# Two constants of the list scheduler that orders a fused attention and ternary FFN kernel

### What does this kernel compute?

```python
# x: (4, 4096, 1024) f32; 16 heads of 64; hidden 4096
def attn(x):
    q, k, v = split(einsum('bse,ehd->bshd', x, qkv_w) + qkv_b)
    logits = einsum('bqhd,bkhd->bhqk', q, k) / sqrt(64)      # causal mask
    return einsum('bqhd,hde->bqe', softmax(logits) @ v, out_w) + out_b

def bitlinear(x, w, b):         # x to int8 steps by its row, w to -1, 0, 1
    return act_quant(x) @ weight_quant(w).T + b

def ffn(x):
    h = gelu(bitlinear(layernorm(x), w1, b1))    # exact gelu
    return bitlinear(layernorm(h), w2, b2)

x = layernorm(x + attn(x))
x = layernorm(x + ffn(x))
```

### What was edited?

The scheduler's assumed latency between engines goes from 0.4 to 0.6 us. The assumed cost of a change of table on ScalarE goes from 0 to 1.0 us; it lowers the priority of a step that needs another table and it delays the simulated engine. No instruction is added, removed or resized by the source; each engine may get its steps in another order, and table loads, which are inserted where two neighbours in that order need different tables, may change in number.

```diff
@@ def reorder
-        LAT = 0.4
+        LAT = 0.6
@@ def reorder
         cur_table = {}
-        TBL_COST = 0.0
+        TBL_COST = 1.0
         while len(order) < total:
```

### Where does the old version spend its time?

One profiled execution on the slowest core, in us unless ns is written; L12 is line 12 of the kernel. 1 busy time (PEld: TensorE's weight loads), 2 busy tenths in 40 slices (PEclk: granted clock), 3 DMA queues, 4 the chain that ended last, 5 costly groups with the idle time before them and its releaser, 6 DMA issues.

```text
span 2764.4 us, 31800 instructions; the slowest of 8 cores (2714.4 to 2764.4 us)
## 1 busy us (share of the span) xinstructions
PE 1782.5 (64%) x9412; PEld 680.7 (25%) x9412; DVE 970.3 (35%) x2271; ACT 1426.2 (52%) x2661; POOL 255.0 (9%) x454
## 2 busy tenths in 40 slices
PE   2999948888577776777672223375757575565756
PEld 1444422222121121222221112121222222222222
DVE  0111100000310113113236565274645556474644
ACT  0322218888388883574341223365564746555563
POOL 0000010000000000000000002121303121121303
PEclk9999869899766797888755555587989887887879
DMA  8110050000273300000104344332515142332515
GB/s 138 32 31 16 1 92 1 1 1 1 48 242 123 122 1 22 25 1 16 31 9 148 104 162 151 84 107 92 169 36 184 51 156 88 111 114 85 162 37 175
DMA packets 63005, 218.70 MB, mean 79 GB/s; under 512 B 12660, under 2 KB 12660, under 8 KB 60533
## 3 DMA queue, kind: packets, MB, share of 16 engines
q0 software_dynamic: 43040, 132.68, 17.9%
q1 hardware_dynamic: 16918, 67.21, 7.3%
q10 hardware_dynamic: 2880, 16.78, 1.8%
HBM read 227.64 MB, written 14.68 MB: 88 GB/s over the span
## 4 chain that ended last, share of the span: by engine, by line
PE 41%; ACT 15%; issue 14%; DVE 14%; DMA 13%; POOL 1%; DVEq 0%; ACTq 0%; SPq 0%; POOLq 0%
PE ps L463 9%; PE ps L1210 7%; ACT ptb L607 5%; PE ps L626 5%; PE ps L585 5%; DMA kvx<-w2spill 4%; PE ps L1462 3%; PE ps L638 3%; PE ps L676 3%; ACT ptb L604 2%; DMA wstA<-w 2%; DMA w2spill<-wstage 2%; PE ps L562 2%; DVE ternb L932 2%; DVE cvx L1358 2%
## 5 line engine op out<-in xcount | busy, mean ns | idle before, releaser
L604 ACT ACTIVATE ptb<-ps 128x512 bf16<-128x512 f32 (+7 forms) x640 | 337.9, 528 | 140.6 <-PE ps L642 108.8
L607 ACT ACTIVATE ptb<-ps 128x512 bf16<-128x512 f32 (+7 forms) x640 | 335.8, 525 | 0.0
L585 PE MATMUL ps<-QT,kvx 64*128 64x512 bf16 (+7 forms) x640 | 249.7, 390 | 128.7 <-ACT ptb L607 113.3
L1462 PE MATMUL ps<-kvx,q2t 128*128 128x512 bf16 x768 | 219.3, 415 | 88.4 <-DMA kvx<-w2spill 56.2
L626 PE MATMUL ps<-ptb,onescb 128*64 128x512 bf16 (+7 forms) x640 | 262.7, 410 | 21.0 <-DVE ptb L618 10.7
L638 PE MATMUL ps<-ptb,kvx 128*64 128x512 bf16 (+7 forms) x640 | 256.3, 400 | 25.7 <-DVE attnT L662 25.7
L630 PE MATMUL ps<-ptb,onescb 128*64 128x512 bf16 (+7 forms) x640 | 269.0, 420 | 0.0
L1210 PE MATMUL ps<-kvx,q1t 128*128 128x512 bf16 x1024 | 258.7, 398 | 9.7 <-DVE q1t L1197 6.6
L463 PE MATMUL ps<-xT,qkvw_sb 128*128 128x512 bf16 x1024 | 256.2, 408 | 6.4 <-DVE xT L453 5.9
L615 DVE TENSOR_TENSOR ptb<-ptb,dmaskb 128x64 bf16<-128x64 bf16 x256 | 49.3, 193 | 599.9 <-ACT ptb L607 598.1
L642 PE MATMUL ps<-ptb,kvx 128*64 128x512 bf16 (+7 forms) x640 | 257.4, 402 | 0.0
(11 more groups left out here) (168 smaller groups left out, 2814.6 us busy)
## 6 DMA issues: line engine op xcount, KB each, us to landing
kvx<-w2spill POOLq DMA_DIRECT2D x256, 256.0 KB, 4.3
wsbuf<-w2spill POOLq DMA_DIRECT2D x128, 256.0 KB, 4.2
wstA<-w SPq DMA_DIRECT2D x32, 512.0 KB, 5.4
wstA<-w SPq DMA_DIRECT2D x8, 2048.0 KB, 9.3
xkvbf<-xkv POOLq DMA_DIRECT2D x8, 1024.0 KB, 8.2
xres<-xq SPq DMA_DIRECT2D x16, 512.0 KB, 3.3
wbuf<-w ACTq DMA_DIRECT2D x16, 512.0 KB, 4.0
wbuf<-w SPq DMA_DIRECT2D x16, 512.0 KB, 3.8
```

Of the source, the lines that this page charges most:

```text
L585: eng.matmul(ps[sA][:, noff:512], kt_ap(kb, p, 0, 64), QT[0:64, p * 512 + noff:(p + 1) * 512], start=True, stop=True, tile_position=(0, 0))
L604: eng.activation(ptb[:, ptA + noff: ptA + 512], ps[sA][:, noff:512], AF.Exp, bias=cSH, scale=c0125)
L607: return eng.activation(ptb[:, ptB + noff: ptB + 512], ps[sB][:, noff:512], AF.Exp, bias=cSH, scale=c0125)
L1462: r = eng.matmul(ps[4 + nn][:, 0:512], q2t[:, gb * 1024 + k * 128: gb * 1024 + (k + 1) * 128], rhs_ap(nn * 512, (nn + 1) * 512), start=(cc ...
```

### How long did it take before?

| what | us |
|---|---|
| median of 2 runs | 2763.68 |
| the profiled execution | 2765.94 |
| its span on the slowest core (core 3) | 2764.4 |
| spans of the 8 cores | 2714.4 to 2764.4 |
| TensorE busy, whole span | 1782.5 (64%) |
| ScalarE busy, whole span | 1426.2 (52%) |
| VectorE busy, whole span | 970.3 (35%) |
| TensorE, ScalarE, VectorE busy in 600 to 1150 us (attention) | 395.76, 374.60, 94.44 of 550 |
| the same in 1500 to 1700 us (ternary weights) | 45.29, 48.17, 119.65 of 200 |
| the same in 2000 to 2200 us (FFN) | 122.48, 117.81, 104.19 of 200 |

### What was predicted before the run?

Waits left by each engine's order were taken to set the gain, mainly in the FFN, where no engine is full. Fewer table loads and the larger latency gave 2763.7 - 13, about 2750 us, range 2695 to 2800 us.

### Did it help?

The edit cost 0.73% of the run time.

The changed kernel takes 2785.79 us (median of 43 runs), against 2768.13 us for the kernel before (42 runs). The ratio is 1.0073, with a 95% interval of 1.0054 to 1.0093, so it is slower by a small amount that is clear of the noise. Executions in which one die (cores 0 to 3, or 4 to 7) ran at a lower clock than the other are left out of all ratios and mean spans, and a profile with such a die is read on its other four cores.

The account below looks back on a forecast made before the run.

Parts of the forecast that it names:

- The step that failed: Attention: score product and previous key block's products come free by the same exponential, so same order, no more than a few us.
- The table loads: FFN, ScalarE: of about 60 loads of 1.283 us, some 12 to 15 go, two thirds on the chain: 10 to 13 us.
- a penalty in the priority would decide close calls: ScalarE's order: the 1.0 us penalty decides only between steps whose paths to the end differ by less than that.
- the forecast gain: Whole kernel, expected from the FFN stage: 13 us off 2763.7 us, to about 2750 us.
- a few us by itself: Larger assumed latency brings steps with many hops forward, which should save a few us more.
- ScalarE's 140.6 us of idle time: Attention: ScalarE idle only 140.6 us ahead of 640 pairs of exponentials, nearly all of it for TensorE.
- The strongest way to a slower kernel: FFN: streamed weight requested later or not landed, one more exposed landing in each of 16 tiles, 68 us, giving 2832 us.

### Why was the prediction wrong?

The forecast was 2750 us, 14 us faster than before. The kernel is slower by 0.73% (interval 0.54 to 0.93%), about 20 us; the mean spans of the cores say 19 us. The time itself, 2785.79 us, lies in the stated range of 2695 to 2800 us; the direction was wrong.

**The main cause.** The larger assumed latency makes the scheduler swap two products on TensorE at 28 places of the attention, one wherever it goes on to the next pair of heads within a query block. There the fourth score product of the new pair is put ahead of its first value product. The value product is what frees the buffer of the third exponential, so ScalarE starts late, and the loop of scores, exponentials and value products, with only two buffers, does not make it up: 1.2 us per pair in the longest block, 24.8 us over the four blocks. By the trace of one core it falls into some 6 us in which TensorE's granted clock is 0.50 and TensorE was busy all the time before the change; behind them ScalarE is busy for over nine tenths of the time. With those 28 places put back, and all else of the change kept, every block was within 0.6 us of its old time and the ratio to the old kernel fell from 1.0073 to 0.9977 (0.9927 to 1.0027). With the 28 swaps alone in the old kernel the attention was 23 us longer and the ratio 1.0073 (1.0013 to 1.0133).

**The step that failed** was the reason for writing the attention off: "a score product and the products of the key block before it come free by the same exponential, whatever latency is assumed, so I expect the same order there". It is true inside a pair of heads, and there the order stayed, but for the first pair of block 2. At a boundary the value product waits for something else: its accumulator is released by the chain Exp of the reciprocal, VectorE product, TensorE, which crosses between engines twice, while the score product waits for an exponential, which crosses once. With the scheduler's guesses the value product is ready 0.35 us + 2 latencies after that Exp, the score product 0.92 us + 1 latency. The two are equal at a latency of 0.57 us. Run alone on the host, the scheduler keeps the old order at 0.57 and has all 28 swaps at 0.58, with either table cost. Going from 0.4 to 0.6 stepped over that point.

**Why the new order is the wrong one on the chip.** In the timeline after the change, the VectorE product takes 0.69 us and the pair of exponentials 1.07 us (449.09 to 450.16). The handovers are 0.17 us (the Exp ends at 449.19, VectorE starts at 449.36) and 0.14 us (the exponential ends at 450.16, TensorE starts at 450.30). From VectorE to TensorE, read with the swap put back, it is 0.14 us too (463.04 + 0.69 to 463.87). Counted from the end of the Exp, the value product is then ready after 1.00 us (0.17 + 0.69 + 0.14), and the score product after 1.11 us (450.30 - 449.19). The value product is ready first. That the old constant gave this order was in part luck: with the measured durations the two would be equal at a latency of 0.28 us (1.07 - 0.10 - 0.69, as the exponentials start 0.10 us before the Exp ends), and at 0.4 us the score product would have come first. The guess of 0.35 us for a VectorE product that takes 0.69 made up for the difference at 0.4 us, and at 0.6 us it no longer did. And where two steps are ready within 0.11 us of each other, what counts is which of them holds up an engine: the value product frees the buffer of the third exponential, while the score product is needed only by the fourth.

**The table loads** were priced at 12 to 15 fewer, worth 10 to 13 us. None went: 61 before and 61 after, each 1.283 us, and also 61 with either constant alone. The assumption was that a penalty in the priority would decide close calls. In the scheduler's own run it decides none: of ScalarE's 1,644 choices, only 7 at the old latency and 15 at the new had steps of both tables to choose from, and the penalty turned not one of them. The scheduler never leaves ScalarE idle to wait for a step of the right table, and a priority can't do that. What the constant does is delay the simulated engine, which shuffles steps but merges no loads.

The Trainium skill, "ScalarE: Activation LUTs", in "What ACT_TABLE_LOAD costs", gives about 1283 ns for a load and about 2.66 us for every switch, with a drain. The trace agrees on the load (1,283 ns in every row) and not on the drain. In the kernel before, one load begins just behind a Ln of 0.19 us, and the next activation begins at 2149.36:

```profile
2147.86 0.19 ACT L1104 ACTIVATE cvals<-cvals 128x1 f32<-128x1 f32 x1
2148.06 1.28 ACT L1233 ACT_TABLE_LOAD   x1
2149.36 0.69 ACT L1233 ACTIVATE h2b<-ps,cvals 128x512 bf16<-128x512 f32 x1
```

So a switch costs 1.3 us here. The measurement decides.

**The FFN** did come out faster: by 14 us in the profile after (1017.5 to 1003.3 us) and 12 us with the swaps undone, which are single executions. The firmest figure is 7.9 us, by which the mean span of that last kernel is below the one before. That is about half to all of the forecast gain, but it was not earned as forecast, since no load was saved. The forecast also gave the larger latency a few us by itself; with the latency alone the FFN was 7.1 us shorter, and with the table cost alone 6.2 us, in one profile each. What moved is the order of steps; which of those moves counts was not isolated.

**One reading was loose.** ScalarE's 140.6 us of idle time ahead of the exponentials were put down to TensorE nearly in full; the rows give 115.4 us to TensorE (108.8 + 6.6) and 17.7 to VectorE.

**The strongest way to a slower kernel** in the forecast was a later weight stream in the FFN, worth 68 us. It did not happen: TensorE's wait for the stream is 54.0 us after and 56.2 us before. The loss was looked for in the FFN, where the engines have free time, and it came from the attention, which had been written off.

### What carries over to other kernels?

A constant of a scheduler's model acts through ties: before changing one, list the pairs of steps whose readiness is close and which cross between engines a different number of times, and compare their modelled times with the durations and handovers of a trace, both of them, since two wrong guesses can cancel until one is changed. A regular loop is not safe because its steady state is; look at its seams, since an offset of about 1 us taken there is carried to the end of the pass and paid again at each seam. A switching penalty in a priority merges nothing unless the scheduler can also hold an engine back; count the choices that it turns before pricing it.

### What did the runs show that I had not expected?

A handover from one engine to the next, with the receiver idle and waiting, took 0.14 to 0.17 us here, where the scheduler assumes 0.4 or 0.6 us. A loop with two buffers kept a delay of about 1.3 us over 26 further key blocks, to the last exponential of the pair. At the change of pair that was looked at, TensorE's granted clock was 0.50 from 449 to 455 us and 1.00 from 456 us on, in both kernels: the swap put idle time of TensorE just where it ran at half speed. And cores that run the same instructions can differ: the K and V projection of the kernel before took 332.6 us on core 5, with a granted clock of 0.98 over its first 330 us, and 353.7 us on core 2, at 0.94. The attention's loss is near this spread, so it was read from medians over cores, stage by stage.
